# GpSimd takes two rescalings of an online softmax and its divisors, with new queue orders on five engines

## The diff under test

Three operations of 8x512 elements on VectorE go to GpSimd: the two that make the argument of the rescaling (`f_was`, then `f_arg[:, 0]`), and the product of the reciprocal denominators with the flags of each segment's last edge (`f_rlast`). A semaphore of its own, `f_new_done`, now tells that VectorE's half of the argument is there. The lists of pieces of SyncE, GpSimd, VectorE, ScalarE and TensorE are put in another order, with other lags.

```diff
@@ -545,8 +545,8 @@
                     sp.dma_start(node_rows(out, at), d_out[:, k]).then_inc(d_stored[k], 16)
 
 
-                walk(sp, GROUPS, [(EACH, 0, d_load), (SPARSE, 5, f_spill_rows), (SPARSE, 12, f_spill_q), (SPARSE, 0, f_load),
-                                  (EACH, 5, d_store), (SPARSE, 5, f_load_flags)], (1, 2, 2 * T), ROUND)
+                walk(sp, GROUPS, [(SPARSE, 6, f_spill_rows), (SPARSE, 6, f_load_flags), (EACH, 0, d_load),
+                                  (EACH, 8, d_store), (SPARSE, 10, f_spill_q), (SPARSE, 0, f_load)], (1, 2, 2 * T), ROUND)
                 nodes_stored(sp)
 
             @block.gpsimd
@@ -588,6 +588,20 @@
                             gather(pool, f_x[:, s, i], x, f_idx[:, k, i // T, i % T:i % T + 1], N - 1, f_got[k])
                     return step
 
+                def f_rescales(a):
+                    s = a.slot(2)
+                    held(pool, pool_passed, f_max_done, a.done())
+                    held(pool, pool_passed, f_exps_done, a.done(1))
+                    pool.tensor_tensor(f_was[:], f_max[:, s, 0:R], f_pen[:, s], ALU.add).then_inc(f_was_done, 1)
+                    held(pool, pool_passed, f_was_done, a.done())
+                    pool.tensor_tensor(f_arg[:, 0], f_was[:], f_max[:, s, 1:R + 1], ALU.subtract).then_inc(f_args_done, 1)
+
+                def f_divisors(a):
+
+                    held(pool, pool_passed, f_rden_done, a.done())
+                    held(pool, pool_passed, f_spread_done, a.done(1))
+                    pool.tensor_tensor(f_rlast[:], f_rden[:], f_last[:, a.slot(2)], ALU.mult).then_inc(f_rlast_done, 1)
+
                 def d_products(a):
 
                     held(pool, pool_passed, d_v_done, a.done())
@@ -611,8 +625,9 @@
                     pool.tensor_tensor(d_out[:, k], d_out[:, k], d_xc[:, k].rearrange("p (j d) -> p j d", j=TD), ALU.add)\
                         .then_inc(d_out_done, 1)
 
-                walk(pool, GROUPS, [(SPARSE, 3, f_gathers((4, 5, 6, 7))), (EACH, 0, d_products), (EACH, 2, d_base),
-                                    (SPARSE, 2, f_gathers((0, 1, 2, 3))), (EACH, 4, d_sum)], (1, 4), ROUND)
+                walk(pool, GROUPS, [(EACH, 3, d_base), (SPARSE, 7, f_rescales), (EACH, 6, d_sum), (EACH, 0, d_products),
+                                    (SPARSE, 8, f_divisors), (SPARSE, 2, f_gathers((4, 5, 6, 7))),
+                                    (SPARSE, 1, f_gathers((0, 1, 2, 3)))], (1, 4), ROUND)
 
             @block.vector
             def _(dve):
@@ -679,6 +694,7 @@
 
                     s = a.slot(2)
                     after(dve, f_exps_done, a.done(1))
+                    after(dve, f_args_done, a.done(1))
                     if first_of(a):
                         dve.memset(f_max[:, s, 0:1], -FAR).then_inc(f_carry_done, 1)
                     else:
@@ -690,10 +706,7 @@
                     dve.tensor_tensor_scan(f_max[:, s, 1:R + 1], f_pen[:, s], bank[0:HEADS, L_], f_max[:, s, 0:1], ALU.add,
                                            ALU.max).then_inc(f_max_done, 1)
                     dve.wait_ge(f_max_done, a.done())
-                    dve.tensor_tensor(f_was[:], f_max[:, s, 0:R], f_pen[:, s], ALU.add).then_inc(f_was_done, 1)
-                    dve.tensor_tensor(f_arg[:, 1], bank[0:HEADS, L_], f_max[:, s, 1:R + 1], ALU.subtract)
-                    dve.wait_ge(f_was_done, a.done())
-                    dve.tensor_tensor(f_arg[:, 0], f_was[:], f_max[:, s, 1:R + 1], ALU.subtract).then_inc(f_args_done, 1)
+                    dve.tensor_tensor(f_arg[:, 1], bank[0:HEADS, L_], f_max[:, s, 1:R + 1], ALU.subtract).then_inc(f_new_done, 1)
 
                 def f_denominators(a):
 
@@ -701,12 +714,6 @@
                     dve.wait_ge(f_exps_done, a.done())
                     dve.tensor_tensor_scan(f_den[:, s], f_ae[:, 0], f_ae[:, 1], 0.0 if first_of(a) else f_den[:, 1 - s, R - 1:R],
                                            ALU.mult, ALU.add).then_inc(f_den_done, 1)
-
-                def f_divisors(a):
-
-                    dve.wait_ge(f_rden_done, a.done())
-                    after(dve, f_spread_done, a.done(1))
-                    dve.tensor_tensor(f_rlast[:], f_rden[:], f_last[:, a.slot(2)], ALU.mult).then_inc(f_rlast_done, 1)
 
                 def f_sums(a):
 
@@ -823,12 +830,11 @@
                     dve.scalar_tensor_tensor(d_shift_y[:, s], stat(d_ybn[:, s], 1), -1.0, d_ry[:, s], ALU.mult, ALU.mult)\
                        .then_inc(d_shift_y_done, 1)
 
-                walk(dve, GROUPS, [(EACH, 0, d_stats), (EACH, 4, d_stats_of_y), (EACH, 4, d_spread_of_y),
-                                   (EACH, 0, d_clipped), (SPARSE, 7, f_maxima), (SPARSE, 9, f_sums),
-                                   (SPARSE, 8, f_denominators), (EACH, 0, d_stats_of_v), (SPARSE, 6, f_products),
-                                   (EACH, 3, d_sums(0)), (EACH, 0, d_dots), (EACH, 4, d_shift_of_y), (EACH, 1, d_gates),
-                                   (SPARSE, 8, f_divisors), (SPARSE, 3, f_stats), (EACH, 1, d_shift), (SPARSE, 4, f_shift),
-                                   (EACH, 3, d_sums(1))], (1, 2, 2 * T), ROUND)
+                walk(dve, GROUPS, [(EACH, 0, d_stats), (SPARSE, 9, f_sums), (EACH, 4, d_stats_of_y),
+                                   (EACH, 4, d_spread_of_y), (EACH, 1, d_gates), (EACH, 0, d_clipped),
+                                   (EACH, 0, d_stats_of_v), (SPARSE, 6, f_products), (EACH, 3, d_sums(0)), (EACH, 0, d_dots),
+                                   (EACH, 4, d_shift_of_y), (EACH, 1, d_shift), (SPARSE, 3, f_stats), (SPARSE, 6, f_maxima),
+                                   (SPARSE, 7, f_denominators), (SPARSE, 4, f_shift), (EACH, 3, d_sums(1))], (1, 2, 2 * T), ROUND)
 
             @block.scalar
             def _(act):
@@ -884,6 +890,7 @@
 
                 def f_exps(a):
                     act.wait_ge(f_args_done, a.done())
+                    act.wait_ge(f_new_done, a.done())
                     after(act, f_spread_done, a.done(1))
                     act.activation(f_ae[:], f_arg[:], ACT.Exp).then_inc(f_exps_done, 1)
 
@@ -964,12 +971,12 @@
                         last.then_inc(d_yn_done[e], 1)
                     return step
 
-                walk(act, GROUPS, [(EACH, 0, zero_piece), (EACH, 3, d_hidden(0)), (EACH, 2, d_normed),
-                                   (EACH, 4, d_roots_of_y), (SPARSE, 5, f_normed), (SPARSE, 6, f_keys), (SPARSE, 4, f_roots),
-                                   (EACH, 2, d_transposed(0)), (SPARSE, 7, f_exps), (EACH, 0, d_roots),
-                                   (EACH, 3, d_hidden(1)), (EACH, 1, d_exps), (EACH, 2, d_transposed(1)),
-                                   (SPARSE, 5, f_relus), (SPARSE, 8, f_reciprocals), (EACH, 4, d_last_norm(1)),
-                                   (EACH, 1, d_roots_of_u), (EACH, 4, d_last_norm(0))], (1,), ROUND)
+                walk(act, GROUPS, [(EACH, 0, zero_piece), (SPARSE, 8, f_exps), (EACH, 3, d_transposed(0)),
+                                   (SPARSE, 7, f_keys), (EACH, 2, d_roots_of_u), (EACH, 4, d_hidden(1)),
+                                   (SPARSE, 9, f_reciprocals), (EACH, 5, d_roots_of_y), (SPARSE, 5, f_roots),
+                                   (SPARSE, 6, f_relus), (EACH, 6, d_last_norm(1)), (EACH, 3, d_transposed(1)),
+                                   (EACH, 1, d_exps), (EACH, 2, d_normed), (EACH, 3, d_hidden(0)), (SPARSE, 5, f_normed),
+                                   (EACH, 5, d_last_norm(0)), (EACH, 0, d_roots)], (1,), ROUND)
 
             @block.tensor
             def _(pe):
@@ -1005,6 +1012,7 @@
                 def f_logits(a):
                     pe.wait_ge(f_prod_done, a.done())
                     after(pe, f_args_done, a.done(1))
+                    after(pe, f_new_done, a.done(1))
                     pe.matmul(bank[0:HEADS, L_], head_of[:], f_prod[:], start=True, stop=False)
                     pe.matmul(bank[0:HEADS, L_], wdis_sb[:], f_w[:, a.slot(U)], start=False, stop=True).then_inc(f_l_done, 1)
 
@@ -1054,10 +1062,9 @@
                         last.then_inc(d_o_done[e], 1)
                     return step
 
-                walk(pe, GROUPS, [(SPARSE, 7, f_spreads), (EACH, 1, d_down(0)), (EACH, 0, d_transposes(0)),
-                                  (EACH, 1, d_up(1)), (EACH, 0, d_transposes(1)), (SPARSE, 4, f_logits),
-                                  (SPARSE, 3, f_transposes), (EACH, 1, d_down(1)), (EACH, 0, d_up(0)),
-                                  (SPARSE, 3, f_products)], (1, 4), ROUND)
+                walk(pe, GROUPS, [(EACH, 2, d_down(0)), (SPARSE, 4, f_transposes), (EACH, 1, d_transposes(1)),
+                                  (EACH, 1, d_up(0)), (SPARSE, 5, f_logits), (EACH, 2, d_down(1)), (SPARSE, 7, f_spreads),
+                                  (SPARSE, 4, f_products), (EACH, 0, d_transposes(0)), (EACH, 1, d_up(1))], (1, 4), ROUND)
 
 
         nc.clear_and_free_semaphores(signals)
```

(4 more changed lines are left out.)

## The program it belongs to

```python
h = relu(layernorm(x))
k, q, v = h @ Wk, h @ Wq, edge_attr_128 @ Wv              # 8 heads of 16
logits = sum(k[src] * q[dst]) / sqrt(16) + edge_weight * W_dis
e = exp(logits - segment_max(logits, dst)[dst])
att = e / (segment_sum(e, dst)[dst] + 1e-16)
he = segment_sum(v * att, dst)
beta = sigmoid([he, h, he - h] @ W_beta)
he = beta * h + (1 - beta) * he
x = x + layernorm(relu((layernorm(he) * g + b) @ W_ff1) @ W_ff2 + he)
# second layer
h = relu(layernorm(x)) @ w_in + b_in
agg = segment_sum(h[src] * (ssp(edge_attr_32 @ w_f1 + b_f1) @ w_f2 + b_f2) * edge_weight, dst)
out = x + ssp(agg @ w_o1 + b_o1) @ w_o2 + b_o2
```

## Where the time went without the edit

| | before |
|---|---|
| time, median of 3 | 3183.18 us |
| profiled execution, its own time | 3187.79 us |
| its span | 3186.1 us |
| PE, DVE, ACT, POOL busy of the span | 73%, 73%, 71%, 72% |
| granted TensorE clock, mean | 0.778 |

### Profiler output for the unedited kernel

One profiled execution on the slowest core, in us unless ns is written; L12 is line 12 of the kernel. 1 busy time (PEld: TensorE's weight loads), 2 busy tenths in 40 slices (PEclk: granted clock), 3 DMA queues, 4 the chain that ended last, 5 costly groups with the idle time before them and its releaser, 6 DMA issues. The chain is left out here.

```text
span 3186.1 us, 46739 instructions
## 1 busy us (share of the span) xinstructions
PE 2311.3 (73%) x9810; PEld 1500.4 (47%) x9810; DVE 2330.0 (73%) x6398; ACT 2271.8 (71%) x5933; POOL 2286.1 (72%) x1538
## 2 busy tenths in 40 slices
PE   3898888888888888888875888888888443333332
PEld 2555555555555555455543666666666322222221
DVE  6899999999999999999977999899997111111111
ACT  3898988988988889888966888888887222222221
POOL 4777776767777677776732788778787688888886
PEclk9998989888998989989876787777777555555555
DMA  6643333333333323333314455555543233333332
GB/s 231 237 156 115 104 115 101 104 109 97 114 101 110 108 92 113 103 115 101 104 64 126 93 96 96 95 95 95 94 85 47 20 31 30 31 30 31 30 30 26
DMA packets 230361, 292.65 MB, mean 92 GB/s; under 512 B 112663, under 2 KB 139502, under 8 KB 230120
## 3 DMA queue, kind: packets, MB, share of 16 engines
q1 hardware_dynamic: 140784, 200.68, 20.7%
q0 software_dynamic: 81536, 62.77, 15.1%
q10 hardware_dynamic: 7800, 26.96, 2.1%
HBM read 155.25 MB, written 136.74 MB: 92 GB/s over the span
## 5 line engine op out<-in xcount | busy, mean ns | idle before, releaser
L1052 PEld LDWEIGHTS bank<-w_c,room 128*128 128x128 f32 x3136 | 454.2, 230 | 173.2 <-issue 117.9
L488 POOL DMA_INDIRECT room<-in_x_dram,room x392 | 451.0, 1151 | 104.9 <-issue 95.7
L1052 PE MATMUL bank<-w_c,room 128*128 128x128 f32 x3136 | 489.8, 321 | 48.6 <-DVE room L795 25.3
L611 POOL TENSOR_TENSOR room<-room 128x1024 f32<-128x1024 f32 x98 | 231.7, 2365 | 254.3 <-ACT room L962 252.5
L1039 PE MATMUL bank<-room,w_c 128*128 128x512 f32 x784 | 393.0, 625 | 0.0
L962 ACT ACTIVATE room<-room 128x128 f32<-128x128 f32 x784 | 328.6, 491 | 82.5 <-DVE room L823 82.4
L1227 POOL DMA_INDIRECT agg<-room x196 | 319.8, 1632 | 86.3 <-issue 58.9
L1227 POOL DMA_INDIRECT out_dram<-room x196 | 317.1, 1618 | 73.8 <-issue 57.4
L595 POOL TENSOR_TENSOR room<-room,wb_row 128x1024 f32<-128x1024 f32 x98 | 228.8, 2335 | 150.9 <-DVE room L741 149.9
L926 ACT ACTIVATE room<-room 128x128 f32<-128x128 f32 x784 | 319.3, 495 | 2.6 <-issue 2.6
L1617 ACT ACTIVATE room<-bank 64x512 f32<-64x512 f32 x49 | 29.0, 591 | 393.2 <-PE bank L1720 393.2
(11 more groups left out here) (207 smaller groups left out, 6118.3 us busy)
## 6 DMA issues: line engine op xcount, KB each, us to landing
room<-in_x_pairs_dram SPq DMA_DIRECT2D x98, 512.0 KB, 4.2
out_dram<-room SPq DMA_DIRECT2D x98, 512.0 KB, 3.0
agg<-zeros ACTq DMA_DIRECT2D x50, 512.0 KB
xd_dram<-room SPq DMA_DIRECT2D x49, 264.0 KB, 2.2
room<-xd_dram SPq DMA_DIRECT2D x49, 264.0 KB, 4.4
room<-in_attrT_dram SPq DMA_DIRECT2D x49, 256.0 KB
q_dram<-room SPq DMA_DIRECT2D x49, 256.0 KB, 4.3
room<-q_dram SPq DMA_DIRECT2D x49, 256.0 KB, 3.2
```

Of the source, the lines that this page charges most:

```text
L488: pool.indirect_dma_start(to, None, dram, bass.IndirectOffsetOnAxis(ap=index, axis=0), bounds_check=last_row, oob_is_err=False).then_inc(s ...
L611: pool.tensor_tensor(d_out[:, k], d_out[:, k], d_xc[:, k].rearrange("p (j d) -> p j d", j=TD), ALU.add)\
L1052: last = pe.matmul(tiles(D_O)[:, j], d_rz[:, e * H2 + h, j * P:(j + 1) * P], w2_c[:, h], start=(h == 0), stop=(h == H2 - 1))
```

## On the chip

Slower: a run takes 6.6% more time than it did.

| | before | after |
|---|---|---|
| time, median | 3182.89 us | 3392.37 us |
| ratio, 95% interval | 1 | 1.0658 (1.0645 to 1.0672) |
| span of the profiled execution | 3186.1 us | 3390.0 us |
| granted TensorE clock, mean | 0.778 | 0.765 |

What follows compares the result with a forecast made beforehand. VectorE was taken to bound the first part, with ScalarE fullest after the move. A gain of 68 us less 10 us for filling and draining gave 3183 - 58, about 3125 us, range 3080 to 3180.

Steps and rivals of the forecast that it cites:

- VectorE sets the pace: In the first part, 0.1 to 1.65 ms, VectorE is busiest, 928 of 1000 us, with few, short gaps.
- Three operations of 0.68 us leave VectorE: VectorE loses 2.0 us per pair of ticks, 99 us over 49 pairs; GpSimd gains 3.6 us per pair and still fits.
- ScalarE becomes the fullest engine: ScalarE has 28.7 us per pair against VectorE's 28.0; a pair takes 30.9 us, 1.4 us less, 68 us overall.
- Ten us for filling and draining: Larger queue lags, GpSimd's last going from 4 to 8 ticks, lengthen filling and draining: 10 us off the gain.
- The new order may dodge the meetings of VectorE and GpSimd or make more: Second effect, either way: VectorE's 128x8 line that met a GpSimd product averages 658 ns, a like operation 170.
- The warning of a slower end: New GpSimd operations hold VectorE 1.2 us each, chain stalls: 3.6 us lost, 2.0 gained per pair; 3260 us; slower 0.23.
- A longer softmax chain stalls the other engines in the new order: In the first part TensorE and ScalarE stall; not sized apart, within the slower case of about 3260 us, slower chance 0.23.

## Looking back

### Why the prediction was wrong

The main cause of the 209 us lost is that the new orders set two small VectorE operations of the gathered rows' normalisation (128x8 elements, 0.17 us before) against GpSimd's additions of the base and of the sum (128x1024, 2.4 us each, back to back), and VectorE, which sets the pace, is held until the additions end. The one operation took 5.03 us on average, through both additions, the other 1.74 us, behind the base alone: 6.4 us more per pair of ticks. Less the 2.0 us that the move took off VectorE this is 4.4 us, over 49 pairs 216 us. With the base alone put behind the gate products in GpSimd's queue, both were at 0.17 us and less, and the kernel took 3193.5 us for 3392.4. With both additions on half of the elements it took 3247.5 us.

- VectorE sets the pace: right. It was busy 928 of 1000 us before and 935 after.
- Three operations of 0.68 us leave VectorE, 2.0 us a pair, and GpSimd does each in about 1.2 us: right. They took 1.08 to 1.26 us there, and GpSimd stayed at 669 of 1000 us. With the three put back under the new orders the kernel took 3555.0 us, so the move saves 163 us under those orders, also because its rescalings keep the two additions apart in every other tick.
- ScalarE becomes the fullest engine and a pair takes 30.9 us: wrong. A pair took 37.0 us (27 in 1000 us), where it had taken 32.8 (61 ticks in 1000 us; the forecast counted 32.3), and ScalarE fell from 890 to 790 of 1000 us, because VectorE kept its share with holds in the place of work.
- Ten us for filling and draining: nothing of it shows. From the start of the last tick's clipping (one VectorE operation on 128x1024 elements a tick) to the end of the span it is 1601 us before and 1587 us after; the loss lies in the 98 ticks, 2.1 us each.
- The new order may dodge the meetings of VectorE and GpSimd or make more: this is the step that failed. The effect was seen in the profile before, 0.49 us on average at one operation, and entered the sum as zero, without a reason. It grew to 6.4 us per pair at two operations that showed none before. The warning of a slower end did name holds, but by the three moved operations, at 1.2 us each, and 3260 us. What held VectorE were operations that had been on GpSimd all along, now in a row of two.
- A longer softmax chain stalls the other engines in the new order: it didn't. The exponentials didn't wait for GpSimd. VectorE's idle time ahead of the running maximum, 4 us of 1000 before, grew to 31, and was back at 4 when the base alone was moved, with the chain as long. With the old orders and only the three operations moved (rescalings behind gathers and gate product) ScalarE stood 6.6 us a pair for them and the kernel took 3428.6 us; other places in the old orders weren't tried.

The Trainium skill's page "SBUF — State Buffer", section "Who interferes with whom", has the rule that a VectorE instruction with two SBUF inputs contends with a GpSimd instruction that reads SBUF. The trace agrees for the first of the two operations, which has two such inputs and ended 0.03 to 0.05 us behind the second addition in 24 of 26 passes. The section "SBUF: two separate sides" of the same page of the Trainium skill adds that the one that starts first has the shared ports for its whole instruction and the other is blocked fully. By the recorded starts the trace doesn't agree with that: the held operation began up to 0.71 us ahead of the first addition and was held nevertheless, and the hold passed over from one GpSimd operation to the next.

Even with those two holds gone the change brought nothing: 3193.5 us against 3185.4 of the kernel before beside it. Three other small operations then met GpSimd, 2.2 us more per pair than before the change, about what the move had saved. No order that was tried keeps the saving.

### What to carry to other kernels

When VectorE sets the pace and GpSimd works beside it, look for small VectorE operations whose mean is many times that of their neighbours of the same shape, and compare their ends with GpSimd's: each such meeting costs what is left of the GpSimd operation, or of a row of them. Before moving work or reordering queues, lay GpSimd's long operations beside VectorE's row statistics and PSUM reads, whose durations didn't change here, and keep two long ones from running in a row; a load table by engine doesn't see this cost. Price the order as a term of its own, with the longest row of GpSimd operations as its bound.

### What the runs showed of the hardware

- The hold isn't limited to one GpSimd operation: a VectorE operation of 0.17 us took 5.4 us, through two additions of 2.38 and 2.34 us. In the other tick of the pair VectorE did get in between the addition of the base and the rescaling that follows it just as closely (it ended at 826.01, the addition at 825.98); why there and not between the two additions stays open.
- The hold begins ahead of the addition's own record, while GpSimd still issues the gather in front of it. In the changed kernel, 400 to 1400 us, all 36 operations of VectorE on 128x8 elements with two SBUF inputs that began during that gather and at most 0.71 us ahead of the base's start were held, and none of the 52 that began 0.73 us or more ahead; none of the 268 that began during a gather with another gather behind it was held. So the hold goes with the addition next in line and not with the gather.
- VectorE operations that write one SBUF tile from another with a constant (TENSOR_SCALAR, 128x8) were held too, 1.78 us on average where the shift of the gathered rows was written so. The page "SBUF — State Buffer" of the Trainium skill says in "Who interferes with whom" that `tensor_scalar` can contend, where its operands let it use both ports, and that `tensor_reduce` on trn2 never does. The hold on TENSOR_SCALAR agrees with the first, though no run shows which ports were used; with the second agrees that the reduction over 128x1024 stayed at 1.21 to 1.22 us on average in every kernel.
- Row statistics and operations with an input in PSUM kept their durations before and after, beside GpSimd's operations: 0.40 to 0.41 us for statistics of 128x256 elements and 0.66 to 0.69 us for operations with 512 elements a row and an input in PSUM.
- An addition or subtraction on GpSimd took 1.26 us on 8x512 elements and 1.27 to 1.30 us on 128x512: here the length of a row counted, not the number of partitions. In the changed kernel multiplications were shorter, 1.08 us on 8x512 elements, and 2.00 us on 128x1024, where additions took 2.35 to 2.40 us.
